# Target attention over a history: TensorE branches to two later blocks of its loop and back, six matmuls go, and the weight copies are split 8 and 8

**Profiler page.** How to read it: one execution, slowest core, us unless ns; L and a number is a source line. 1 busy time by engine, 2 the same in 40 slices (tenths; PEclk the granted TensorE clock), 3 DMA queues, 4 the chain that set the end, 5 groups by cost and what they waited for, 6 DMA issues and landing times.

```text
span 103.0 us, 3789 instructions; the slowest of 8 cores (100.6 to 103.0 us)
## 1 busy us (share of the span) xinstructions
PE 77.0 (75%) x1534; PEld 52.3 (51%) x1534; DVE 74.5 (72%) x86; ACT 44.7 (43%) x160; POOL 26.6 (26%) x83
## 2 busy tenths in 40 slices
PE   0159764992499985986490499999899999599951
PEld 0133220461137953853280273784685977488740
DVE  3804895886699994994898876099999989626510
ACT  2240169602291295026902536027439126776421
POOL 5700998000240070006100520006006006152100
PEclk9999999999556999999999556999999999999999
DMA  0999999999999999999999999999999982010000
GB/s 12 274 258 274 293 325 291 347 342 341 317 344 317 379 337 323 342 324 329 366 338 310 332 333 354 335 333 323 326 309 345 315 284 92 1 32 6 6 0 25
DMA packets 5485, 27.13 MB, mean 263 GB/s; under 512 B 608, under 2 KB 992, under 8 KB 3552
## 3 DMA queue, kind: packets, MB, share of 16 engines
q1 hardware_dynamic: 5472, 26.95, 80.4%
HBM read 26.81 MB, written 0.13 MB: 262 GB/s over the span
## 4 chain that ended last, share of the span: by engine, by line
DMA 42%; PE 31%; issue 10%; DVE 6%; ACT 6%; SPq 2%; ACTq 0%; DVEq 0%
DMA x<-hist 42%; PE ps_ctx L576 13%; PE ps_scores L541 10%; DVE xT L295 4%; PE ps_scores L549 2%; ACT keys L453 2%; SPq L230 2%; ACT weights L207 2%; PE ps_ctx L583 2%; PE ps_trans L597 1%; DVE weights L356 1%; PE ps_ctx L604 1%; PE ps_scores L530 1%; ACT outW L476 1%; DVE x L319 1%
## 5 line engine op out<-in xcount | busy, mean ns | idle before, releaser
L295 DVE STREAM_TRANSPOSE xT<-x 128x1024 f32<-128x1024 f32 (+5 forms) x34 | 57.8, 1725 | 11.6 <-DMA x<-hist 11.4
L207 POOL COPY weights<-probsT 32x104 f32<-32x104 f32 (+2 forms) x61 | 16.0, 261 | 62.3 <-DVE probsT L308 49.8
L541 PE MATMUL ps_scores<-xT,keys 128*32 128x128 f32 (+4 forms) x544 | 28.9, 362 | 3.7 <-DVE xT L295 2.9
L576 PE MATMUL ps_ctx<-x,weights 128*32 128x128 f32 x768 | 26.1, 284 | 6.3 <-issue 5.1
L207 ACT COPY weights<-probsT 32x104 f32<-32x104 f32 (+2 forms) x77 | 20.6, 268 | 13.4 <-DVE probsT L308 10.7
L541 PEld LDWEIGHTS ps_scores<-xT,keys 128*32 128x32 f32 x544 | 17.8, 123 | 13.9 <-issue 11.2
L576 PEld LDWEIGHTS ps_ctx<-x,weights 128*32 128x32 f32 x768 | 21.3, 113 | 4.6 <-issue 3.8
L413 ACT ACTIVATE probs<-ps_scores,negmax 128x416 f32<-128x416 f32 (+2 forms) x9 | 5.1, 571 | 24.4 <-DVE negmax L299 24.4
L299 DVE TENSOR_REDUCE negmax<-ps_scores 128x1 f32<-128x417 f32 (+2 forms) x9 | 4.8, 531 | 7.0 <-PE ps_scores L549 6.8
L530 PE MATMUL ps_scores<-masked,picks 128*128 128x416 bf16 (+2 forms) x9 | 3.4, 381 | 5.1 <-issue 3.7
L308 DVE STREAM_TRANSPOSE probsT<-probs 128x416 f32<-128x416 f32 (+2 forms) x9 | 4.8, 531 | 1.4 <-ACT probs L413 1.4
(11 more groups left out here) (61 smaller groups left out, 46.2 us busy)
## 6 DMA issues: line engine op xcount, KB each, us to landing
x<-hist SPq DMA_DIRECT2D x10, 1024.0 KB, 17.0
x<-hist SPq DMA_DIRECT2D x15, 512.0 KB, 12.4
x<-hist SPq DMA_DIRECT2D x5, 1152.0 KB, 21.4
x<-hist SPq DMA_DIRECT2D x2, 640.0 KB, 19.5
x<-consts SPq DMA_DIRECT2D x1, 384.0 KB, 3.7
x<-hist SPq DMA_DIRECT2D x1, 384.0 KB, 14.3
x<-hist SPq DMA_DIRECT2D x1, 256.0 KB, 14.0
mask_in<-mask SPq DMA_DIRECT2D x1, 200.0 KB, 7.9
```

What stands on the lines that cost most here:

```text
L207: last = engine_copy(weights[g % 2][QUAD * a:QUAD * (a + 1), t0:t1, tile, a, :], probsT[g % 2][QUAD * tile:QUAD * (tile + 1), t0:t1, a, :])
L295: nc.vector.transpose(xT[g % 2][:, c0:c1], x[k][:, c0:c1]).then_inc(xT_ready, 1)
L541: last = nc.tensor.matmul(ps_scores[u % 2][QUAD * tile:QUAD * (tile + 1), first:first + (full - s0) * QUAD], keys[:, b, n0 + tile].rearran ...
L576: op = nc.tensor.matmul(ctx_bank(u)[QUAD * tile:QUAD * (tile + 1), :], held[:, t, tile].rearrange("p a m -> p (a m)"), x[g % XBUFS][:, at: ...
```

**Starting point.**

| what | value |
|---|---|
| time, median of 3 runs (lowest to highest) | 104.72 us (103.58 to 105.03) |
| profiled execution: its time, span of the slowest core (core 2) | 104.62 us, 103.0 us |
| spans of cores 0 to 7 | 101.7, 102.2, 103.0, 101.0, 102.1, 100.6, 101.7, 101.7 us |
| busy: TensorE matmul, VectorE, ScalarE, GpSimd | 77.0, 74.5, 44.7, 26.6 us |
| HBM read over the span | 262 GB/s; the DMA engines are busy at 0.99 of their time from 20 to 80 us |
| chain that ended last, by engine | DMA 42%, PE 31%, issue 10%, DVE 6%, ACT 6% |
| instruction queues q8 and q14 | 9 packets with 0.15 MB, 4 packets with 0.03 MB |
| ScalarE copies `weights<-probsT` (L207) | 77 copies, 20.6 us busy, 268 ns each |

**Task.**

```python
def ref(target_item, history_sequence, mask, W_q, W_k, W_v, W_o):   # (2048,128), (2048,200,128), (2048,200)
    q = target_item @ W_q.T
    k = history_sequence @ W_k.T
    v = history_sequence @ W_v.T
    q = q.reshape(B, 4, 32)
    k, v = (z.reshape(B, -1, 4, 32).transpose(0, 2, 1, 3) for z in (k, v))
    scores = einsum('bhd,bhld->bhl', q, k) / SCALE            # SCALE = 32 ** 0.5
    scores = where((mask != 0)[:, None, :], scores, -inf)
    out = einsum('bhl,bhld->bhd', softmax(scores), v)
    return out.reshape(B, 128) @ W_o.T
```

**Change tried.** TensorE gets two "visits": a branch to a pad placed in a later block, where one register is written, and a branch back. The first, to `third_group` (in the block of `u == 2`, behind `transpose_ctx`), stands behind the set-up's two wide products. The second, to `fourth_group` (in the block of group 3, behind `transpose_ctx`), stands behind the scores of group 0, in turn 0 only. The pads are jumped over when their block is run. The six matmuls of `keep_busy` go. ScalarE places the keys of group 0 before it copies `woT`. ScalarE's weight copies of all units but B1 go from 9 to 8, GpSimd's from 7 to 8. VectorE transposes the last piece of `x` before the probabilities of A1.

```diff
     def act_copies(u):
-        return COPIES[0:5] if u >= B1 else COPIES[0:9]
+        return COPIES[0:5] if u >= B1 else COPIES[0:8]
...
-        return COPIES[11:16] if u >= B1 else COPIES[9:16]
+        return COPIES[11:16] if u >= B1 else COPIES[8:16]
...
             transpose_rows(B1, 5)
+            transpose_rows(B1, 6)
             transpose_probs(A1)
-            transpose_rows(B1, 6)
...
-            act.wait_ge(woT_ready, 1)
-            nc.scalar.copy(woT, ps_trans[:, 2 * P:3 * P]).then_inc(woT_copied, 1)
             act.wait_ge(keys_zeroed, 1)
             act.wait_ge(uT_ready, 1)
             place_keys(0)
+            act.wait_ge(woT_ready, 1)
+            nc.scalar.copy(woT, ps_trans[:, 2 * P:3 * P]).then_inc(woT_copied, 1)
...
-            def keep_busy(n, spare):
-
-                for _ in range(n):
-                    nc.tensor.matmul(spare, zeros[:, 0:P], zeros[:, 0:spare.shape[1]], start=True, stop=True)
...
+            visited = pe.alloc_register("visited")
+
+            def visit(name):
+
+                nc.br(f"{name}_pad", engines=[mybir.EngineType.PE])
+                nc.switch_bb(f"{name}_home")
+
+            def pad(name):
+                nc.br(f"{name}_past", engines=[mybir.EngineType.PE])
+                with nc.body(f"{name}_pad", valid_engines=[mybir.EngineType.PE]):
+                    pe.reg_mov(visited, 1)
+                    nc.br(f"{name}_home", engines=[mybir.EngineType.PE])
+                nc.switch_bb(f"{name}_past")
...
                 nc.tensor.matmul(ps_u[c][:], tgtT[c][:].rearrange("p a n b -> p (a n b)"), scoreW,
                                  start=True, stop=True).then_inc(u_ready, 1)
+            visit("third_group")
             nc.tensor.transpose(ps_trans[:, 2 * P:3 * P], wo, ident[:]).then_inc(woT_ready, 1)
...
             pe.wait_ge(uT_ready, 1)
-            keep_busy(6, ps_y[:])
             pe.wait_ge(picks_ready, PAIR)
...
                     if u == 0:
+                        with pe.If_eq(turn, 0):
+                            visit("fourth_group")
                         with pe.If_ne(turn, 0):
...
                     if u == 2:
                         transpose_ctx(u - 2)
+                        pad("third_group")
                         weighted(u - 1, 1)
                 with pe.If_eq(turn, 0):
                     scores(LOOPED - 1, 0)
                     scores(LOOPED - 1, 1)
                     weighted(LOOPED - 2, 0)
                     transpose_ctx(LOOPED - 3)
+                    pad("fourth_group")
                     weighted(LOOPED - 2, 1)
```

**After the run.** The kernel now needs 2.9% more time.

The changed kernel takes 107.79 us (median of 4 runs, 106.92 to 109.64) against 104.65 us (4 runs, 103.58 to 105.03): ratio 1.029 [1.024, 1.035], slower. The run of 109.64 us fell in a slower state of the chip, and the ratio leaves it out. The forecast was 102.5 us. In the profiled execution (106.92 us) the cores span 104.9, 102.9, 102.1, 104.0, 102.6, 105.3, 103.8 and 103.4 us; core 5 is the slowest and is read here.

The account below looks back on a forecast made before the run. TensorE's code-fetch stalls were taken to hold the slowest core, with data bounding it near 100.5 us. Gains 2.4 + 0.2 = 2.6, less about 0.4 for differing cores, left 2.2 off 104.7: 102.5 us, range 101.0 to 104.3.

Parts of the forecast that it names:

- the visits remove the stalls they aim at: TensorE's stalls in group 2's block (1.18 us) and group 3's (3.94 us) are code fetches, which the visits load earlier.
- The size of the second visit's pause: Behind group 0's scores: the second visit may lengthen the existing 3.46 us pause by 2 to 3 us.
- its harmlessness: Group 1 starts late, but the 1.18 us stall goes and TensorE waits for `xT` before group 3: zero at the end.
- The first visit was taken as free: In the set-up, it takes the place of six warming matmuls (2.72 us), with slack behind it until 17.94.
- The rest: New copy split ends ScalarE's 1.05 us wait at 88.79: gain 0.2 us; reordered transpose zero, slower-clock scores of group 0 absorbed.
- What a removed stall is worth: Group 3's block: cores stalling 3.94 and 1.35 us ended at 103.0 and 100.6, so the slowest can win about 2.4 us.
- that ceiling: After `xT` of group 5 lands at 66.99, TensorE runs almost without a gap, so the end stays near 100.5 us.
- strongest way to the other side: Loaded code does not stay, each visit pays two fetches, about 3.5 us each: 106.5 us; over 2% slower had chance 0.10.

**Why the prediction was wrong.**

**The main cause: the second visit, from behind group 0's scores into the block of group 3, is paid and brings nothing.** The changed kernel took 1.029 times the one before [1.024, 1.035]. With that visit alone left out it took 0.995 times [0.991, 0.998]; with both left out 0.986 [0.978, 0.994]. With the same branches going to pads right behind the place they leave it took 0.993 [0.989, 0.997], so the cost is in entering distant code.

**The failed step: that the visits remove the stalls they aim at.** The prediction took the 1.18 us in group 2's block and the 3.94 us in group 3's for code fetches and supposed that a visit brings them forward. After the change the slowest core stalls 0.92 and 4.14 us at these places. Code that had to be fetched once is fetched twice: packets on the instruction queue, 16 KB each, were 9 without visits, 11 with the first alone, 13 with both. If visited code had lasted until it was run, each visit would have saved later what it fetched, and the count would have stayed at 9. A second trip made at once needed no further packet, and yet group 3's block stalled again, 5.12 us on one core, some 30 us later. Time alone is not the reason: in the kernel before no core had a packet from 64 to 86 us, inside the loop's second turn, so code that TensorE met in order in the first turn was still there some 35 us later. Code fetched by a trip ahead of its turn did not; what gives it up, the return or the fetches that follow, stays open.

The Trainium skill, "Runtime: NRT & Kernel Launch", section "Instruction fetch mechanics", says that each engine's instruction memory is refilled as a FIFO in blocks of 16 KiB, and that a taken branch to a block outside the current window waits for a fetch. The trace agrees on the 16 KB and on the trips: the pause grew to 7.2 us where they went far and stayed at 2.89 to 4.63 us where the pads stood close. It also shows that a long branch need not wait so long: at the one back to the loop's start, over the whole body, TensorE stood still for 0.25 to 1.09 us on the cores of the kernel before. The section also says that the cost of passing from one block to the next is mostly hidden; here the measurement differs. With the DMA engines busy at 1.00 and 0.99 of their time (40 to 42 and 54 to 58 us, core 2 of the kernel before), TensorE stood still for 1.18 and 3.94 us inside straight runs of matmuls, and in the second case one packet was on the queue in the microsecond from 55 on, before TensorE went on at 58.16. That these two stalls are block boundaries is argued from that order in time, and from where they stand. In the kernel before the second comes ahead of the last product before the transposition; with the visits added and nothing else, ahead of the fourth last; with the six warming matmuls gone as well, behind the transposition. It moves with the amount of code ahead of it, as the edge of a block does. No run tested it by itself.

**The size of the second visit's pause was right, its harmlessness was not.** The prediction gave the second visit 2 to 3 us of added pause and counted zero for the end. Over the eight cores the median pause went from 4.4 to 7.2 us, as forecast. Group 1 began at 31.7 us in the median instead of 27.3, later scores of group 0 included. Between the slowest cores of the two kernels it began 5.3 us later (32.59 - 27.25). Waits for transposed history took up a part: at group 5's second scores 3.0 us were left (75.69 - 72.68), and at the end 2.3 (105.3 - 103.0). The rest was not absorbed: the stall in group 3's block remained, and the weighted sum of group 2, which frees a history buffer, ended at 65.7 instead of 62.3. The load waiting for that buffer came too late, and the stream fell to 187 GB/s from 342 in the 5 us from 65 on. On a core of the same execution where that sum ended at 62.4, the stream kept 337 GB/s and the core ended at 102.1 us.

**The first visit was taken as free.** It goes from the set-up into group 2's block, and is a stall of 3.6 to 4.7 us in the set-up. With it alone the kernel took 103.79 us, without any visit 102.98, on one chip: 0.8 us by the medians, though the intervals of the two ratios overlap (0.991 to 0.998, 0.978 to 0.994). Without it the second visit is worse: 111.79 us, with a pause of 13.0 to 14.9 us. Why isn't known.

**The rest was undersized.** The prediction gave 0.2 us to the split of the weight copies, 8 and 8, and nothing to the missing warming and the new orders. Together they gave 1.4 us (102.98 for 104.42; 0.6 to 2.3 by the interval). 0.7 us of that can be seen: the wait for the last weight copies of group 6 is 0.33 us instead of 1.05. The shares of the other parts weren't separated.

**What a removed stall is worth was not shown.** The prediction read 2.4 us from two cores of the kernel before: one that stalled 3.94 us in group 3's block and ended at 103.0, one that stalled 1.35 us and ended at 100.6, then stopped by data. Without visits the cores ended at 100.2 to 101.2 us, near that ceiling, but with the stalls still there: 3.30 us on a core that ended at 100.3, 0.95 us on one that ended at 100.2. So the ceiling came out, and not by the step that was to reach it, which is luck; in that kernel 2.35 us more of the stall went with 0.1 us at the end.

**The way it could go wrong was named.** The prediction's strongest way to the other side was that the loaded code does not stay and 106.5 us follow. It was given too small a chance: the profile of before showed that code met in order lasts into the second turn, but nothing in it showed that code fetched by a branch ahead lasts over the return, and most of the forecast rested on it.

**What to carry to other kernels.**

A stall with no releaser in straight code may be instruction fetch, and the packets of the instruction queue, counted before and after, tell whether a remedy works: 13 for 9 means that code is fetched twice. Only a count that stays the same, with a stall that goes, would show a prefetch. Do not send an engine through distant code to warm it unless a run shows that the code stays until it is used. And before counting a delay as absorbed, follow it to the wait that frees the next buffer of a saturated stream: slack there is measured in queued bytes, and once gone the delay is in the end time.

**What the runs showed of the hardware.**

- A trip into distant code and back, with the DMA queues full, lengthens a pause from 4.4 to 7.2 us in the median, and in one kernel from 3.8 us (without visits, median) to 13.0 to 14.9. In the kernel before with both visits added, one core of eight paused 15.88 us where the others paused 7.02 to 8.36.
- Branches and returns within nearby code cost little if anything: ratio 0.993 [0.989, 0.997] with two such trips, 0.986 [0.978, 0.994] without, and the intervals overlap.
- Code that TensorE met in order was still there a loop turn later: no packet on the instruction queue between about 64 and 86 us in the kernel before, on any core. Code fetched by a trip ahead was waited for again some 30 us later (0.94 to 5.12 us over the cores, with the trip made twice).
- From 18 to 26 us the granted clock of the eight cores was 0.76 to 1.00 with the six warming matmuls, 0.59 to 1.00 in the changed kernel, and 0.60 to 1.00 without warming and without visits. Without warming and with near pads six of the eight cores had 1.00, so the missing matmuls alone don't decide it. Without warming and without visits the kernel was faster than before all the same.
